# A banded-attention layer with a routed product: head 0's maximum placed earlier, contexts and transposed scores reordered, routing steps spread over the first pass

## The edit

Head 0's maximum stands ahead of the attention residual add on VectorE. In the stage of the transposed scores one more part of the down product stands inside the stage, a group's first context product stands in the middle of the scores before those that reuse its slots, and the first input transposes and projections of the next batch have other places; the first pass has the same order as the others there. The last block's mask is one instruction in place of two. In the first pass the later weights are made before the output bias, the routing choice and starts stand between head maxima, the starts are summed in three steps in place of seven, and the expert list is made before the slots. At the start the input transposes, the K and the V projection stand ahead of the Q projection and the Q bias.

```diff
# VectorE
-                if k == 0:
-                    link(nc.vector.memset(r_bias, 0.0))
-                    dve.wait_ge(setup_mm, 1)
...
+            link(nc.vector.memset(r_bias, 0.0))
+            for k in range(KD):
+                until(dve, nT_ready, 0, k + 1)
+                nc.vector.tensor_copy(nT_h[:, k, :], input_bank[k][:, :]).then_inc(nTh_done, 1)
...
             def route_starts():
...
-                for e in range(NE - 1):
-                    link(nc.vector.tensor_tensor(r_start[:, e + 1:e + 2], r_start[:, e:e + 1], r_groups[:, e:e + 1],
-                                                 ALU.add))
+                for src, dst, step in ((r_start, r_groups, 1), (r_groups, r_start, 2), (r_start, r_groups, 4)):
+                    nc.vector.tensor_copy(dst[:, 0:step], src[:, 0:step])
+                    link(nc.vector.tensor_tensor(dst[:, step:NE], src[:, step:NE], src[:, 0:NE - step], ALU.add))
+                link(nc.vector.tensor_copy(r_start, r_groups))
...
             def last_masks(b, p):
-                for h in range(2):
-                    done = nc.vector.copy_predicated(last[:, :, h, :], wraps[:, :].rearrange("p (i r) -> p i r", r=HALF),
-                                                     zeros[:, :].rearrange("p (i r) -> p i r", r=HALF))
-                done.then_inc(last_ready, 1)
+                nc.vector.copy_predicated(last, both(wraps[:, :]), both(zeros[:, :])).then_inc(last_ready, 1)
...
             def iteration(b, c, d, ahead):
                 if c is None:
                     wide_bias()
+                    later_weights()
                     output_bias()
...
                     rest_of_banks(c, mix_bank, cn_h, cTh_done, cn_l, cTl_done)
+                if b is not None:
+                    head_max(b, 0)
                 if c is not None:
                     after_attention(c, 0)
                     after_attention(c, 1)
                     aggregate2(c)
                 if b is not None:
-                    for h in range(LOW_AT):
+                    for h in range(1, LOW_AT):
                         head_max(b, h)
-                if c is None:
-                    later_weights()
...
                     for h in range(LOW_AT, NH):
                         head_max(b, h)
+                        if c is None and h == LOW_AT:
+                            route_choice()
+                        if c is None and h == 8:
+                            route_starts()
...
                     save_ctx(b, 0)
                     if c is None:
-                        route_starts()
+                        route_experts()
# TensorE
-                    for i in range(2, 6):
+                    for i in range(2, 5):
                         down(c, i // 4, i % 4)
                 if b is not None:
                     scores_T(b, 0)
-                    if c is None:
-                        route_scores()
                     max_transposes(b, 1)
                     if c is not None:
-                        down(c, 1, 2)
+                        down(c, 1, 1)
                     scores_T(b, 1)
                     if c is not None:
+                        down(c, 1, 2)
+                    scores_T(b, 2)
+                    if c is not None:
                         down(c, 1, 3)
-                    scores_T(b, 2)
...
-                    scores_T(b, 3)
-                    if early:
+                    scores_T(b, 3, (0, 1))
+                    context(b, 0, 0)
+                    scores_T(b, 3, (2, 3))
+                    if ahead:
                         input_transposes(b + 1, c, (1,))
-                    for g in range(2):
-                        for half in range(2):
-                            context(b, g, half)
-                            scores_T(b, 2 * g + 4, (2 * half, 2 * half + 1))
-                            if early and (g, half) != (0, 0):
-                                project_qk(b + 1, 0, 0, 2 * g + half - 1)
-                        scores_T(b, 2 * g + 5)
-                    if c is None:
-                        route_rows()
+                    scores_T(b, 4, (0, 1))
+                    context(b, 0, 1)
+                    scores_T(b, 4, (2, 3))
+                    if ahead:
+                        project_qk(b + 1, 0, 0, 0)
+                    scores_T(b, 5)
+                    context(b, 1, 0)
+                    scores_T(b, 6, (0, 1))
+                    context(b, 1, 1)
+                    scores_T(b, 6, (2, 3))
+                    if ahead:
+                        project_qk(b + 1, 0, 0, 1)
+                    scores_T(b, 7)
+                    if ahead:
+                        project_qk(b + 1, 0, 0, 2)
                     context(b, 2, 0)
                     context(b, 2, 1)
-                    if ahead and c is None:
-                        input_transposes(b + 1, c)
-                        project_qk(b + 1, 0, 0)
+                    if c is None:
+                        route_rows(b)
...
             input_transposes(0, None)
-            project_qk(0, 0, 0)
+            qkv_biases()
             project_qk(0, 0, 1)
+            q_bias()
             project_v(0, 0)
+            project_qk(0, 0, 0)
             iteration(0, None, None, True)
```

More of the change, by code:

```diff
@@ L694, in q_hi @@
             def q_hi(b, g):
-                until(act, qk_ready, b, 2 * g + 1)
+                until(act, qk_ready, b, 2 if isinstance(b, int) and b == 0 and g == 0 else 2 * g + 1)
                 for par in range(2):
@@ L872, in _ @@
                                                wqkv_h[:, k, :].bitcast(F32), ALU.mult, ALU.subtract)
-                if k == 0:
-                    link(nc.vector.memset(r_bias, 0.0))
-                    dve.wait_ge(setup_mm, 1)
[L876 to L879, removed]
+            link(nc.vector.memset(r_bias, 0.0))
+            for k in range(KD):
+                until(dve, nT_ready, 0, k + 1)
+                nc.vector.tensor_copy(nT_h[:, k, :], input_bank[k][:, :]).then_inc(nTh_done, 1)
+            for k in range(KD):
+                until(dve, nTh_done, 0, k + 1)
+                nc.vector.tensor_tensor(nT_l[:, k, :], input_bank[k][:, :], nT_h[:, k, :].bitcast(F32), ALU.subtract)\
+                    .then_inc(nTl_done, 1)
+            dve.wait_ge(setup_mm, 1)
+            link(nc.vector.tensor_tensor(qkv_bias[:, :], score_bank[0][:, 0:6], qkv_bias[:, :], ALU.add))
+            for part in (0, BIAS_LO):
+                last = nc.vector.tensor_copy(r_bias[:, :, part:part + 1], qkv_bias[:, 0:KD].unsqueeze(2))
+            last.then_inc(setup_dve, 1)
             dve.wait_ge(setup_mm, 2)
@@ L937, in route_starts, with route_experts @@
                 link(nc.vector.tensor_scalar(r_int[:, 0:NE], ffn_bank[0][:, NE * NT:NE * NT + NE], float(SLOTS - 1), None, ALU.add))
+                dve.sem_inc(route_dve, 1)
                 link(nc.vector.tensor_scalar(r_int[:, 0:NE], r_int[:, 0:NE], SLOTS.bit_length() - 1, None,
                                              ALU.arith_shift_right))
-                nc.vector.tensor_copy(r_groups, r_int[:, 0:NE])
-                link(nc.vector.memset(r_start, 0.0))
-                for e in range(NE - 1):
-                    link(nc.vector.tensor_tensor(r_start[:, e + 1:e + 2], r_start[:, e:e + 1], r_groups[:, e:e + 1],
-                                                 ALU.add))
-            def route_slots():
+                nc.vector.memset(r_start, 0.0)
+                link(nc.vector.tensor_copy(r_groups, r_int[:, 0:NE]))
+                link(nc.vector.tensor_copy(r_start[:, 1:NE], r_groups[:, 0:NE - 1]))
+                for src, dst, step in ((r_start, r_groups, 1), (r_groups, r_start, 2), (r_start, r_groups, 4)):
+                    nc.vector.tensor_copy(dst[:, 0:step], src[:, 0:step])
+                    link(nc.vector.tensor_tensor(dst[:, step:NE], src[:, step:NE], src[:, 0:NE - step], ALU.add))
+                link(nc.vector.tensor_copy(r_start, r_groups))
+            def route_experts():
                 link(nc.vector.memset(r_gexp, 0.0))
@@ L951, in route_slots @@
                                                         ALU.is_ge, ALU.add))
-                nc.vector.tensor_copy(unit_expert[:, :], r_gexp[:, 0:(NUNIT + 5) * RUN])
+                link(nc.vector.tensor_copy(unit_expert[:, :], r_gexp[:, 0:(NUNIT + 5) * RUN]))
+            def route_slots():
                 link(nc.vector.tensor_scalar(r_start, r_start, float(SLOTS), None, ALU.mult))
@@ L975, in route_table @@
                 dve.wait_ge(route_mm, 3)
-                nc.vector.tensor_scalar(r_gexp, ffn_bank[1][:, 0:NCOL], 0.0, EMPTY, ALU.is_equal, ALU.mult)
-                link(nc.vector.tensor_scalar(r_tmp, ffn_bank[1][:, 0:NCOL], const("first_row"), None, ALU.add))
+                nc.vector.tensor_scalar(r_gexp, score_bank[0][:, 0:NCOL], 0.0, EMPTY, ALU.is_equal, ALU.mult)
```

(84 more changed lines are left out.)

## The computation

```python
# x: (32, 512, 256); 16 heads of 16; window 128
n1 = _layernorm(x)                                  # outer
def attn(x):                                        # x = n1
    h = layer_norm(x, ln1_w, ln1_b)
    q, k, v = h @ Wq + bq, h @ Wk + bk, h @ Wv + bv
    scores = einsum('blhd,bmhd->bhlm', q, k) * scale + bias   # bias: causal, 128 back
    ctx = einsum('bhlm,bmhd->blhd', softmax(scores), v)
    x = x + ctx @ Wo + bo
    h2 = layer_norm(x, ln2_w, ln2_b)
    return x + gelu(h2 @ W1 + b1) @ W2 + b2         # 256 -> 1024 -> 256
x = x + attn(n1)
# routing: depends on the position alone, not on x
idx = argmax(position_code @ sign(tile_sigs).T)     # one of 8 experts per position
x = x + take(_layernorm(x) @ W[e].T + b[e], idx)
```

## The kernel as it stood

| | before |
|---|---|
| median of 3 runs | 2421.53 us (2416.64 to 2422.56) |
| the profiled execution | 2420.65 us, span 2418.9 us |
| granted TensorE clock, mean | 0.979 |
| TensorE matmul busy | 2310.3 us (96%) |
| TensorE weight load busy | 1853.2 us (77%) |
| VectorE busy | 1617.3 us (67%) |
| ScalarE busy | 1097.7 us (45%) |
| GpSimd busy | 1433.3 us (59%) |

### Its profile

The page is one execution under the profiler, slowest core; times in us unless marked ns, Lnnn a source line. Parts: engine busy times, 40 slices in busy tenths (PEclk is TensorE's granted clock), DMA queues, the critical chain, the costliest instruction groups (busy, mean ns, idle before and its releaser), DMA issues.

```text
span 2418.9 us, 54864 instructions
## 1 busy us (share of the span) xinstructions
PE 2310.3 (96%) x15556; PEld 1853.2 (77%) x15557; DVE 1617.3 (67%) x4902; ACT 1097.7 (45%) x2072; POOL 1433.3 (59%) x2613
## 2 busy tenths in 40 slices
PE   6799999999999999999999999999999999997998
PEld 5578887777777778887777778778888777766776
DVE  5567677667767677767666676777767766653664
ACT  1244444444455444444444445444444444444564
POOL 2355555665566665555666556666555566652676
PEclk7699999999999999999999999999999999998999
DMA  6134555444444445455444344444555544343552
GB/s 161 19 86 107 106 105 101 101 92 89 92 93 92 93 93 106 106 106 105 101 101 84 92 93 93 92 91 101 106 106 105 105 98 97 84 80 114 188 188 98
DMA packets 153805, 246.03 MB, mean 102 GB/s; under 512 B 36258, under 2 KB 96034, under 8 KB 153762
## 3 DMA queue, kind: packets, MB, share of 16 engines
q1 hardware_dynamic: 141092, 211.96, 41.8%
q0 software_dynamic: 12672, 33.58, 3.8%
HBM read 58.76 MB, written 52.43 MB: 46 GB/s over the span
## 4 chain that ended last, share of the span: by engine, by line
PE 79%; DVE 8%; issue 5%; DMA 3%; POOL 2%; ACT 2%; SPq 1%; DVEq 0%; POOLq 0%; ACTq 0%
PE ffn_bank L1323 23%; PE ffn_bank L1470 13%; PE score_bank L1487 11%; PE mix_bank L1506 9%; PE score_bank L1421 8%; PE mix_bank L1323 4%; PE score_bank L1352 2%; DVE x L1038 2%; PE score_bank L1323 2%; POOL out_rows L668 1%; DMA q_pad<-ctxT 1%; PE ffn_bank L1661 1%; PE mix_bank L1430 1%; PE ffn_bank L1330 1%; DVE stats L1044 1%
## 5 line engine op out<-in xcount | busy, mean ns | idle before, releaser
L612 POOL TENSOR_SCALAR_AFFINE_SELECT probs<-probs 128x256 f32<-128x256 f32 x1536 | 597.3, 431 | 31.2 <-ACT probs L732 31.2
L732 ACT ACTIVATE probs<-score_bank 128x512 f32<-128x512 f32 (+1 forms) x1024 | 470.7, 567 | 229.7 <-PE score_bank L1487 225.9
L1470 PE MATMUL ffn_bank<-w,hidden 128*128 128x256 f32 x2048 | 491.2, 381 | 0.0
L1470 PEld LDWEIGHTS ffn_bank<-w,hidden 128*128 128x128 f32 x2048 | 367.8, 190 | 38.7
L1078 DVE TENSOR_REDUCE row_max<-score_bank 128x2 f32<-128x256 f32 x1024 | 383.4, 416 | 0.0
L1421 PE MATMUL score_bank<-k_stack,q_pad 96*128 96x192 f32 (+2 forms) x2048 | 329.5, 289 | 41.2 <-DVE row_max L1078 38.2
L1421 PEld LDWEIGHTS score_bank<-k_stack,q_pad 96*128 96x128 f32 x2048 | 299.3, 195 | 77.8 <-DVE row_max L1078 35.0
L1014 DVE COPY_PREDICATED probs<-wraps,v_ones 128x128 f32<-128x128 uint32 x512 | 208.5, 460 | 205.4 <-ACT probs L732 205.2
L1487 PE MATMUL score_bank<-q_pad,k_stack 98*128 98x512 f32 (+1 forms) x1024 | 328.1, 420 | 2.8 <-DMA q_pad<-ctxT 1.6
L717 ACT ACTIVATE hidden<-ffn_bank,b_col 128x512 f32<-128x512 f32 x256 | 176.2, 688 | 325.3 <-PE ffn_bank L1323 302.8
L1071 DVE COPY_PREDICATED score_bank<-wraps_half,score_bank 128x128 f32<-128x128 uint32 x1024 | 250.1, 290 | 108.8 <-PE score_bank L1421 103.0
(11 more groups left out here) (200 smaller groups left out, 3922.6 us busy)
## 6 DMA issues: line engine op xcount, KB each, us to landing
q_pad<-q_h SPq DMA_DIRECT2D x512, 128.0 KB, 2.4
k_stack<-k_h SPq DMA_DIRECT2D x512, 64.0 KB, 2.0
q_pad<-q_l SPq DMA_DIRECT2D x256, 128.0 KB, 2.4
attended<-shape_constants SPq DMA_DIRECT2D x32, 544.0 KB, 10.9
x_in<-in_L_attn_x SPq DMA_DIRECT2D x32, 512.0 KB
k_stack<-k_l SPq DMA_DIRECT2D x256, 64.0 KB, 2.0
hidden<-attended SPq DMA_DIRECT2D x18, 512.0 KB, 3.9
ctxT<-attended SPq DMA_DIRECT2D x8, 512.0 KB, 4.0
```

The costliest lines, as they stand in the source:

```text
L612: done = nc.gpsimd.affine_select(out=block[:, s], in_=block[:, s], compare_op=ALU.is_ge, fill=0.0, base=0 if sign == 1 else WINDOW - P, pa ...
L732: nc.scalar.activation(probs[:, p % 4, 4 * P * kc:4 * P * kc + n], score_bank[kc][:, 0:n], ACT.Exp, scale=SCALE).then_inc(exp_done, 1)
L1470: last = mm(bank[:, D * (t % 2):D * (t % 2) + D], hidden[:, m, P * t:P * t + P], w2[:, m, :], start=m == 0, stop=m == NM - 1)
```

## A guess before measuring

The prediction took TensorE, busy 96% of the span, to bound the kernel. Head 0's maximum (25 us), the transposed scores (18 us) and the first pass (14 us) summed to 57 us: 2421.5 to about 2365 us, range 2345 to 2392.

## Timing with the edit

Run time stayed within half a per cent, down by 0.39%.

| | before | after |
|---|---|---|
| median of 8 runs | 2421.34 us (2416.64 to 2424.45) | 2411.46 us (2404.16 to 2417.94) |
| ratio, 95% interval | | 0.9961 (0.9943 to 0.9980) |
| the profiled execution | 2420.65 us, span 2418.9 us | 2416.40 us, span 2414.7 us |
| granted TensorE clock, mean | 0.979 | 0.979 |
| TensorE matmul busy | 2310.3 us | 2309.4 us |

The account below looks back on a forecast made before the run.

Parts of the forecast that it names:

- Head 0's maximum: VectorE, each pass: moved ahead of the residual add it fills idle time, saving 0.8 us over 31 passes, 25 us.
- The danger that was named: Residual add on VectorE: held the whole 1.53 us, 22 us lost, 2443 us; chance of slower by over 0.3%: 0.06.
- The transposed scores: Transposed-score stage: a down product moved in fills weight-load waits and the stage begins earlier; 0.6 us a pass, 18 us.
- The first pass: First pass: later weights', routing and projection waits shrink, routing steps give some back, earlier projections save; 14 us in all.
- The earlier first projections: First pass, first projections standing earlier: save some 3 us.
- The later weights' wait: First pass: this 4.67 us wait should go into an idle stretch of VectorE.
- the routing steps between maxima: First pass, between head maxima, where VectorE sets the pace: give back perhaps 4 us.
- The routing wait: First pass: the 7.62 us wait for the routing should mostly go.

## Looking back

### Why the prediction was wrong

The forecast was 2365 us; the change gave 2411.46 us, 9.9 us faster, not 57. **The main cause: the new order of the transposed-score stage made TensorE ready for that stage before the row maxima had landed, because their small transfer stood in SyncE's queue behind a 544 KB zeroing transfer (the later of its two parts landed 8.9 us after its issue on average, 2.3 us without the zeroing ahead of it), and the same order made nothing shorter inside the stage.** With the zeroing issued behind the row maxima and nothing else altered, the changed kernel took 2382.32 us, ratio 0.9867 to the kernel before; with the old stage order in the changed kernel 2380.56 us, ratio 0.9847; the change as it is has 0.9961.

**Head 0's maximum (25 us forecast): right, to its size.** The step was that the maximum fits into VectorE's idle time ahead of the residual add, and that TensorE saves the 0.84 us wait in each pass. With this move alone the kernel before took 2393.17 us beside 2414.61: 21.4 us. The trace agrees in detail: the second normalisation's transposes start 1.07 us sooner in the pass (15.19 us, before 16.26). The danger that was named, that the second normalisation is held up, is there only in a trace: 0.27 us a pass of waiting for GpSimd's normalised rows.

**The transposed scores (18 us forecast): the step that failed.** It said that weight loads wait 2.3 us a pass for ScalarE's exponentials, that one more down product (0.7 us) moved into the stage fills part of it, and that the stage begins earlier. Neither gain reached the end of the pass.

First, the earlier begin ran into a transfer that hardly any wait of the kernel before had shown. The row maxima, which the transposed scores need, landed 40.13 us into the pass for a need at 41.0: hidden by less than a microsecond, and so nearly absent from the list of waits (two, 1.1 us in all). Head 0's maximum and the moved down product together made TensorE ready at about 39.3, where its weight loads then stood idle 0.99 us a pass on average. The row maxima were issued 0.87 us sooner than before, but the zeroing ahead of them, issued at 28.3 us of the pass in both kernels, took 10.8 us (median), and they landed at 40.08. The kernel before with the zeroing moved behind took 2414.28 us beside 2414.61: the queue's order was free as long as the need came late. Head 0's maximum alone still fitted (need at 40.1, landing at 39.64 on average); taking out the 0.7 us down product as well did not.

Second, what the new order filled inside the stage it lost again there. Without the transfer's wait the stage begins 0.87 us sooner (39.28, against 40.15 us with only the maximum and the zeroing moved in the kernel before) and is 0.86 us longer (25.41, against 24.55), for 0.70 us of work moved in. In time, too: these two kernels took 2382.32 and 2389.63 us, and the first pass alone is 8.7 us shorter in the former (113.18 us, 121.90 in the latter). The waits of TensorE's weight loads show where it went, from 300 to 2000 us (total, times, longest), in the kernel before:

```profile
PEld score_bank L1487 <- ACT probs L732: 60.7, 207, 0.4
...
PEld mix_bank L1506 <- issue: 23.4, 78, 0.4
...
PEld ffn_bank L1323 <- issue: 10.3, 52, 0.2
```

and in the changed kernel:

```profile
PEld score_bank L1515 <- ACT probs L732: 46.1, 154, 0.4
...
PEld mix_bank L1534 <- issue: 37.3, 106, 0.4
...
PEld ffn_bank L1338 <- issue: 24.7, 78, 0.6
```

The waits named ScalarE fell by 14.6 us, 0.56 us a pass, about what the forecast took. The idle time of weight loads ahead of context products (`mix_bank`) rose by 13.9 us, and that ahead of the first projections (`ffn_bank`) by 14.4 us.

Nor could all of the 2.3 us be filled. The weight loads of the changed kernel in one pass:

```profile
1480.42 0.30 PEld L1515 LDWEIGHTS score_bank<-q_pad,k_stack 98*128 98x128 f32 x2 [0.41 <-ACT probs L732]
...
1482.65 0.30 PEld L1515 LDWEIGHTS score_bank<-q_pad,k_stack 98*128 98x128 f32 x2 [0.20 <-ACT probs L732]
1483.52 0.30 PEld L1338 LDWEIGHTS ffn_bank<-nT_h,wqkv_h 128*128 128x128 f32 x2 [0.57 <-issue]
...
1486.23 0.30 PEld L1515 LDWEIGHTS score_bank<-q_pad,k_stack 98*128 98x128 f32 x2 [0.41 <-ACT probs L732]
```

and ScalarE's in the same stretch:

```profile
1475.44 3.60 ACT L732 ACTIVATE probs<-score_bank 128x512 f32<-128x512 f32 x8
...
1480.96 1.96 ACT L732 ACTIVATE probs<-score_bank 128x512 f32<-128x512 f32 x4 [0.58 <-PE score_bank L1515]
```

The gap of 0.41 us at 1480.42 is put down to ScalarE, but the exponentials which those scores need (pair 2, the end of the group from 1475.44) were done at 1479.04, and ScalarE itself then waits 0.58 us for TensorE. Four such gaps a pass, 0.41 or 0.20 us and 1.22 us together, stand behind groups of context products, whose stationary tile is 128x32. They are the same in the kernel before and after, and in all 26 passes of both the exponentials needed had ended at least 0.86 us before the load. So about half of the 2.3 us that were counted as time to be filled could not be: the remaining 1.1 us a pass in the kernel before were waits for ScalarE indeed, with the exponential ending 0.05 us ahead of the load. With the second half of the next batch's input transposes moved ahead of a context, two of the four gaps lost ScalarE's name and kept their length. That they are the cost of going from one kind of matmul to the other is read from their places and not tried by itself. The Trainium skill, TensorEngine Tiling (Array Packing), section Key Properties, says that a change of tiling mode, and not only of the tile, drains TensorE; the 0.41 us agree with that.

The 0.57 us at 1483.52 are part of what was lost again: the second half of the next batch's input transposes had moved behind a context, so that VectorE finished the low part of the input too late for the first projection. With these transposes ahead of that context, and the zeroing behind the row maxima, the kernel took 2367.13 us, ratio 0.9791, and the stage was 0.32 us shorter than with the zeroing moved alone (25.09 us, 25.41).

**The first pass (14 us forecast): 8.6 us came.** It ends at 113.44 us, before at 122.05. The part behind the first transposed scores is 15.5 us shorter. Of this, 8.0 us are routing products on TensorE that now stand ahead of that place, and TensorE's granted clock in this part, a mean over its two levels, was 0.79 of full speed, before 0.67; what the clock gave was not separated from the waits. Two steps missed. The earlier first projections were counted as 3 us saved; the first scores came 4.3 us later (38.10 us, before 33.84). The later weights' wait of 4.67 us was counted as won and the routing steps between maxima as 4 us lost; that wait is gone, but from the first scores to the first transposed scores it took 2.6 us longer. These are three lines of TensorE's timeline in the first pass of the changed kernel:

```profile
13.13 1.94 PE L1345 MATMUL ffn_bank<-ident,normed 128*128 128x128 f32 x8 [13.13 <-POOL normed L522]
...
94.06 1.29 PE L1534 MATMUL mix_bank<-probs,v_ones 128*32 128x256 f32 x16 [3.31 <-DVE probs L1026]
...
104.26 2.05 PE L1321 MATMUL score_bank<-hidden 128*128 128x168 f32 x7 [3.63 <-DVE hidden L979]
```

TensorE now begins with the input transposes, which wait until 13.13 us for GpSimd; before, it began with the small bias products at 9.18 us. The routing wait is 3.63 us, not gone, and a new one of 3.31 us stands ahead of a context product. With the old stage order the first pass ends at 107.63 us, so 5.8 us of it too go to the new order.

The direction was right, the size was not: three gains were summed as if each led to the end, while the first and the second met in one wait. Of the 47 us that did not come, that wait took some 22 us (ratio 0.9961 with it, 0.9867 without); most of the rest is the 18 us of the stage, and the first pass and head 0's maximum came out 5.4 and 3.6 us short.

### What to carry to other kernels

Before summing gains of several moves on one engine, list what else must have arrived at the place they all lead to, with its arrival time: the transfer here landed 0.9 us ahead of need, showed hardly a wait, and yet capped everything beyond 0.9 us. Look at what stands ahead of a small, awaited transfer in its queue, and issue the bulk behind it. Before counting a wait as fillable, check in the other engine's timeline whether what is waited for was really late: here half of a wait of 2.3 us a pass carried the name of an engine whose result had been ready 0.86 us or more before the load. And when a wait shrinks, see whether the idle time has come back under another name.

### What the runs showed of the hardware

Two 16 KB transfers were issued 2.3 us behind a 544 KB one on SyncE's queue; the later of them landed 8.9 us after its issue on average (26 passes), and 2.3 us after it when both were issued ahead of the large one. Issued 0.87 us sooner behind the same large transfer, they landed no sooner (40.08 us into the pass, 40.13 before). The Trainium skill, DMA: Bandwidth & Descriptors, section Queues, rings and completion order, says that the transfers of one sequencer share one ring on each DMA engine, whose descriptors are consumed in ring order; the 8.9 and 2.3 us agree with that.

TensorE's weight loads stood idle for 0.41 or 0.20 us behind groups of context products with a 128x32 stationary tile, four times a pass and alike in the kernel before, the changed one and the variants, with what they needed ready 0.66 us or more before the load. What sets these gaps was not tried by itself.
